# One step later in each unit: the second value burst, the outputs' copy and their turning

### What does this kernel compute?

```python
# x: (8, 512, 128); 16 heads of 8 channels; hidden 384
qp, kp, vp = split(x @ in_w.T + qkv_bias, 3)
scores  = einsum('bhsd,bhtd->bhst', qh, kh) / sqrt(8)
out     = einsum('bhst,bhtd->bhsd', softmax(scores), vh)      # heads joined again
x = layernorm(x + out @ out_w.T + out_b)
h = silu(x @ (w_gate/127).T) * (x @ (w_up/127).T)
x = layernorm(x + h @ (w_down/127).T)
```

### Which lines change?

Three positions within a unit move from one step to the next. The second value burst of the unit before is issued after `score_b` of step 4 and not of step 3; ScalarE's copy of the outputs follows the exponential of step 4 and not of step 3; TensorE turns the outputs after step 7 and not after step 6. VectorE's division stays at step 7, the first burst at step 0 and `turn_shift` at step 2 (1 in the last units). In the last unit nothing is turned inside the loop, as before: that turning stands behind the loop. In unit 5 the turning of the first half's rows stays at step 3, and so now comes ahead of the second burst.

```diff
-KEEP_AT, TURN_AT, FINISH_AT = 3, 6, 7
+KEEP_AT, TURN_AT, FINISH_AT = 4, 7, 7
...
-                if s == 3 and u >= 1:
+                if s == 4 and u >= 1:
                     for kt in (2, 3):
                         weigh_values(u - 1, kt)
```

### What did one profiled run look like?

One profiled execution on the slowest core, in us unless ns is written; L12 is line 12 of the kernel. 1 busy time (PEld: TensorE's weight loads), 2 busy tenths in 40 slices (PEclk: granted clock), 3 DMA queues, 4 the chain that ended last, 5 costly groups with the idle time before them and its releaser, 6 DMA issues.

```text
span 87.5 us, 2223 instructions; the slowest of 8 cores (86.4 to 87.5 us)
## 1 busy us (share of the span) xinstructions
PE 76.6 (88%) x611; PEld 38.9 (44%) x613; DVE 57.9 (66%) x130; ACT 57.1 (65%) x118; POOL 11.0 (13%) x37
## 2 busy tenths in 40 slices
PE   2979799899978999999999999999899999869900
PEld 1335353333323444454444444446444657757700
DVE  4104969999979979999999999751230135734570
ACT  2307667312438779599696996976899944965910
POOL 6400004920010100101001010010400000003200
PEclk9999999999999999999999999999999999999995
DMA  0989037877102103003021000000000000000022
GB/s 1 224 214 296 15 42 114 117 134 112 24 7 43 23 0 52 18 2 60 0 50 19 2 0 4 13 0 0 6 0 7 0 0 0 0 0 0 7 60 60
DMA packets 4295, 3.78 MB, mean 43 GB/s; under 512 B 572, under 2 KB 3772, under 8 KB 4284
## 3 DMA queue, kind: packets, MB, share of 16 engines
q1 hardware_dynamic: 4140, 3.37, 19.3%
q10 hardware_dynamic: 144, 0.26, 1.4%
HBM read 1.64 MB, written 0.26 MB: 22 GB/s over the span
## 4 chain that ended last, share of the span: by engine, by line
PE 66%; DVE 10%; issue 9%; ACT 6%; DMA 5%; DVEq 1%; POOL 0%; ACTq 0%; POOLq 0%
PE ps_o L338 19%; PE ps_a L301 13%; PE ps_b L320 9%; DVE neg_max L655 7%; DMA first<-first_in 5%; PE ps_m L363 3%; PE ps_b L397 2%; PE ps_b L257 2%; PE ps_a L411 2%; PE ps_b L403 2%; ACT L595 1%; ACT L593 1%; PE ps_a L378 1%; PE ps_a L267 1%; PE ps_m L352 1%
## 5 line engine op out<-in xcount | busy, mean ns | idle before, releaser
L655 DVE TENSOR_REDUCE neg_max<-ps_a 128x1 f32<-128x512 f32 x64 | 40.2, 684 | 3.3 <-PE ps_a L301 3.1
L537 ACT ACTIVATE probs<-ps_b 128x512 f32<-128x512 f32 x60 | 32.9, 598 | 8.7 <-PE ps_b L320 7.9
L301 PE MATMUL ps_a<-k_stack,q_stack 64*128 64x512 bf16 x64 | 21.3, 381 | 1.2 <-DVE neg_max L655 0.3
L320 PE MATMUL ps_b<-q_stack,k_stack 64*128 64x256 bf16 x120 | 19.8, 270 | 0.2
L338 PE MATMUL ps_o<-probs,v_ones 128*32 128x256 f32 x256 | 17.1, 384 | 0.0
L301 PEld LDWEIGHTS ps_a<-k_stack,q_stack 64*128 64x128 bf16 x64 | 5.8, 93 | 13.2 <-issue 12.3
L338 PEld LDWEIGHTS ps_o<-probs,v_ones 128*32 128x32 f32 x256 | 7.3, 109 | 6.0 <-issue 3.6
L320 PEld LDWEIGHTS ps_b<-q_stack,k_stack 64*128 64x128 bf16 x120 | 6.9, 94 | 4.3 <-issue 2.7
L796 POOL CAST max_parts<-neg_max 128x8 bf16<-128x8 f32 x7 | 1.3, 192 | 36.1 <-DVE neg_max L655 36.1
L250 PE MATMUL ps_a<-warm 128*128 128x512 bf16 x8 | 3.6, 628 | 1.6 <-DVE warm L611 1.6
L250 PE MATMUL ps_b<-warm 128*128 128x512 bf16 x14 | 4.9, 387 | 0.0
(11 more groups left out here) (113 smaller groups left out, 89.6 us busy)
## 6 DMA issues: line engine op xcount, KB each, us to landing
q_stack<-q_parts SPq DMA_DIRECT2D x14, 64.0 KB, 2.7
k_stack<-k_parts SPq DMA_DIRECT2D x6, 128.0 KB, 3.8
w_int<-ffn_in SPq DMA_DIRECT2D x1, 576.0 KB, 7.0
pick<-pick_in SPq DMA_DIRECT2D x1, 384.0 KB, 5.8
later<-later_in SPq DMA_DIRECT2D x1, 256.5 KB, 6.1
xT<-xT_in ACTq DMA_DIRECT2D x1, 256.0 KB, 4.2
out<-result SPq DMA_DIRECT2D x2, 128.0 KB, 1.8
first<-first_in SPq DMA_DIRECT2D x1, 129.5 KB, 4.4
```

The lines of the kernel that those rows point to most:

```text
L301: pe.matmul(ps_a[:, n % BANKS, :], q_stack[rows, half, g, j // 2, P * t:P * (t + 1)], k_stack[rows, p, :], start=True, stop=True).then_inc ...
L320: last = pe.matmul(b_bank(m)[:, HALF * i:HALF * (i + 1)], k_stack[rows, p, k0:k0 + P], q_stack[rows, half, g, j // 2, :], start=True, stop ...
L537: act.activation(probs[:, u % 2, kp, j, :], b_bank(m), ACT.Exp, scale=SCORE_SCALE).then_inc(exp_done, 1)
L655: dve.tensor_reduce(neg_max[:, u % 2, j % 2, at:at + 1], ps_a[:, n % BANKS, :], AX.X, ALU.max, negate=True).then_inc(a_reduced, 1)
```

### How long did it take before?

| | |
|---|---|
| time, median of 3 | 88.82 us (88.75 to 89.78) |
| profiled execution: its time, span of the slowest core | 89.06 us, 87.5 us |
| spans of the 8 cores | 86.4 to 87.5 us |
| granted TensorE clock, 8 cores | 0.985 to 0.993 |
| busy: TensorE, VectorE, ScalarE | 76.6, 57.9, 57.1 us |
| unit 3, from 41.78 to 47.38 us: TensorE, VectorE, ScalarE busy | 5.50, 5.28, 4.70 of 5.60 us |
| chain that ended last | TensorE 66%, VectorE 10%, issue 9%, ScalarE 6%, DMA 5% |

### What was predicted before the run?

The prediction took the shift's DMA loop to hold units 1 to 5 at 5.60 us each; 0 there plus about 0.2 us for the tail gave 89.0 us, between 88.2 and 89.7, within 2% at 0.87.

### What happened to the run time?

New time over old: 1.0048, so close to no change.

The changed kernel takes 89.62 us, the median of 20 runs (89.11 to 91.28), against 89.20 us for the kernel before in as many runs beside it (88.51 to 91.42). The ratio is 1.0048, with a 95% interval of 1.0026 to 1.0071: 0.43 us more, between 0.23 and 0.63. It is a small loss, and a real one.

What follows compares the result with a forecast made beforehand.

Steps and rivals of the forecast that it cites:

- 0 for units 1 to 5: Units 1 to 5: the change touches no link of the shift's DMA loop, so 5 units x 0.
- about 0.2 us for the tail: Units 6 and 7 and the weighing behind the loop: later copy and turning, entered in the sum as about 0.2 us.
- What closes that loop is the DMA of the shift: Units 1 to 5: the shift's DMA, 2.84 us from issue to step 0's score_b, holds the unit at 5.60 us.
- The gap moves to the next reduction and stays at about 0.2 us: VectorE's 0.21 us gap behind the second burst, units 1 to 5: moves one reduction on, size kept, costing the unit nothing.
- The rival named beside the forecast: VectorE's gap is on the loop after all: 6 x 0.21 = 1.3 us given back, for 87.5 us; no separate chance given.
- The tail is 0.2 to 0.4 us later: Units 6 and 7: the copy comes one exponential later, turning waits for it; priced at 0.2 to 0.4 us later.

### Why was the prediction right in its number and wrong in its reasons?

The forecast was no change that matters, 0.2 us up to 89.0 us, in a range of 88.2 to 89.7. Measured were 89.62 us beside 89.20 us for the kernel before, 0.43 us more (0.23 to 0.63). The direction and the verdict are right. The sum behind them, 0 for units 1 to 5 and about 0.2 us for the tail, is wrong in both terms: units 1 to 5 lost 0.54 us and the tail gained 0.12. The errors partly cancelled, and that the number came near is luck.

**The main cause.** The loss is in units 1 to 5, in a loop of VectorE and TensorE. Score_a k is the tile of maxima that TensorE scores in step k, and reduction k is VectorE's work on it. Three banks hold the maxima's scores. TensorE scores a tile into a bank that a reduction has just freed, the second burst then holds TensorE for 1.0 us, and only then does VectorE get its next tile. With the burst behind step 3 this path starts at the unit's first reduction: score_a 3 needs the bank of reduction 0. Behind step 4 it runs through the second reduction as well, because score_a 4 needs the bank of reduction 1, and that one waits 0.07 us for score_a 1, which the first burst delays. So both bursts stand on one loop, with the two reductions between them, and the unit grows from 5.60 to 5.67 us. When score_b of step 0 was made 0.1 us earlier by leaving out the shift's DMA and its wait, the first five reductions of the changed kernel took 3.07 and not 3.14 us, and units 2 to 4 fell to 5.60 us, their length without the change. Units 2 to 4 account for 0.22 us of the loss, unit 1 for 0.14, unit 5 for 0.18; 0.12 us come back later. With the whole change made in units 1 to 5 alone, the way from the turning of the shift in unit 1 to that in unit 6 took 28.88 us, as in the changed kernel, against 28.34 before.

**"What closes that loop is the DMA of the shift": wrong.** It rested on two equal periods: the DMA was issued every 5.60 us, and step 0's score_b followed 2.84 us later. With the DMAs and the wait left out of the kernel before, the unit still took 5.60 us. Equal periods show that things turn together, not which of them turns the rest. The traces alone had a sign of it: from the DMA's issue to the weights of step 0's score_b it was 2.84 us before and 2.91 after, while that score_b stood 0.23 us behind its score_a in both. The DMA's part in the loss is smaller: the 0.10 us that waiting for it puts between the two stand on the changed kernel's loop, although its data had come.

**"The gap moves to the next reduction and stays at about 0.2 us": wrong in size, and wrong that it is free.** VectorE's gap behind the second burst became 0.28 us. The rival named beside the forecast, that this gap is on the loop after all, was right in its premise; it expected the gap to close, and it widened. The Trainium skill ("Perfetto Trace Analysis", section Optimization Strategy) says that the same gap repeating on the engine that should be busiest can mean too few buffers for the next tile. The trace agrees as far as it goes: the gap stood at 0.21 us in each of units 2 to 4, behind a burst longer than the ring of three banks covers. A fourth bank was not tried.

**"The tail is 0.2 to 0.4 us later": wrong sign.** From unit 6 to the end of the weighing the changed kernel was 0.12 us faster. In unit 6 ScalarE had waited 0.43 us for the second burst before its copy; with the exponential of step 4 ahead of the copy that wait is filled, and the copy starts no later, 2.69 us behind the turning of the shift in both kernels (58.40 and 58.75):

```profile
61.09 0.37 ACT L557 COPY o_raw<-ps_o 128x256 f32<-128x256 f32 x1 [0.43 <-PE ps_o L338]
```

```profile
61.44 0.37 ACT L557 COPY o_raw<-ps_o 128x256 f32<-128x256 f32 x1
```

This was read from the traces and not tried by itself. The forecast looked at the copy and the turning as if they alone moved. Moved alone, they did cost: 1.3 us, of which 0.74 in that stretch by the trace. The burst moved alone cost 1.6 us; ScalarE then waited 0.73 us for it in unit 3 with work in hand behind the copy. All three together cost 0.43 us.

**What stays open.** Unit 5 lost 0.18 us, more than the others. There the turning of the first half's rows now stands ahead of step 4's score and of the burst, and TensorE waits 0.29 us at it for ScalarE's copy of the shift; in the kernel before, the burst stood ahead of it and the trace shows no such wait. This was read from the traces and not tried by itself. Unit 1's 0.14 us has the same form as the others (score_a 4 waits for VectorE, score_a 3 did not), and was not removed by any run: without the DMAs unit 1 still took 0.14 us more with the change than without it.

### What carries over to other kernels?

Where a long burst of one engine stands on a ring of buffers, ask which release the tile ahead of it waits for: a step later means one more release on the path, and any stall of that release is paid in every round. Two chains with one period look alike in a timeline; take the suspected wait out before building a sum on it. What parts of a change cost one by one does not say what they cost together, where one engine's work feeds the next one's: the burst moved alone cost 1.6 us, its copy and turning alone 1.3, all three 0.4.

### What was not expected of the hardware?

A row that merges several instructions can hide idle time: four reductions back to back took 2.48 us and with a short wait inside 2.54, and no bracket shows the 0.06 us. And TensorE's wait for a DMA whose data were in could still cost time: score_b of step 0 followed its score_a by 0.23 us with the wait, 2.88 us after the issue in the kernel before and 2.94 in the changed one, and by 0.13 us without it. The 0.10 us are no fixed price: with the copy and the turning moved alone, the turning ran up to score_a, and score_b followed it by 0.02 us, with the same wait (core 1):

```profile
39.39 0.39 PE L301 MATMUL ps_a<-k_stack,q_stack 64*128 64x512 bf16 x1
39.41 0.38 PE L320 MATMUL ps_b<-q_stack,k_stack 64*128 64x256 bf16 x2
```

What makes the difference was not tried.
